# Node groups of a graph layer: one product in three split passes, one more subtraction on VectorE, statistics in another place, a normalisation with one operation less on GpSimd

## The chip, the cores and the metric

The kernel runs on one core of a Trainium2 chip. The metric is device time in microseconds (us) of one execution. TensorE is PE in the profile (its weight loads are PEld), VectorE is DVE, ScalarE is ACT, GpSimd is POOL, SyncE is SP.

## What is computed

A graph layer over 50,000 nodes with 128 features and 12,500 edges (the functions `layernorm`, `relu` and `gelu` are the usual ones, all in 32-bit floats):

```python
h0  = relu(normalise(x))                      # outer norm
xn  = layernorm(h0, g1, b1)
msg = relu(xn[src] + edge_attr)
aggr = segment_sum(msg, dst, 50000)           # aggregate table
h = (1 + eps_gin) * xn + aggr                 # z in the kernel
h = relu(h @ Wg1 + bg1) @ Wg2 + bg2           # the change is in  h @ Wg1
x2 = h0 + h
xn2 = layernorm(x2, g2, b2)                   # the change is in its place and form
f = gelu(xn2 @ Wf1 + bf1) @ Wf2 + bf2
out = x + (x2 + f)
```

## The kernel before, in words

An edge stage fills `aggregate_table`; then the node stage goes over the nodes in 98 groups of 512 rows (a tile is 128 partitions by 4 rows by 128 features). The node stage is a software pipeline: each engine has a function `period(mean, norm, gin, norm2, mlp)` that is unrolled in a fixed order, and in one turn the five names are five different groups. With `mlp` = group t, `norm2` is t+1, `gin` t+2, `norm` t+3 and `mean` t+4. Nothing reorders the instructions, so an engine's program order is the order of the code, and semaphores (`n_...`) are all that ties the engines.

What each engine does in one turn, in order:

- PE (`period` of the tensor block): transposes z(t+2) into the bank `ps_zy`; the rest of the down products of group t-1 into `ps_y` (L900 to L905); the up products of t, `up` (L890), chunks 0 and 1; the product z @ Wg1 of t+2 into `ps_a` (L936); the transposes of the result of t-1 into the same bank `ps_zy`; up chunk 2; the product with Wg2 into `ps_g` (L946, L949); up chunk 3; the first down product; the transposes of xn2(t+1) into `ps_x`.
- ACT: copies `ps_zy` to `zT` (L505); `h` (L513); `yT` (L485); the gelus (L493, L498) with `aT` (L524) and `u` (L535) between them; copies `ps_x` to `xT_hi` (L545).
- DVE: `x2` of t+1 (L735), the statistics of `u` (L740), `xT_lo` of t (L748), then two small results, `mv2` (L753) and `var12` (L759), on which POOL waits, then the statistics of x2, `raw3` and `mv3` (L765, L771), and on them `var3` (L776); the statistics of a new x (L782), `w` (L789), `z` (L815), and `y` (L724), which also frees `ps_zy`.
- POOL: `res` (L403), the two inverse roots `r12` (L411) and `r3` (L418), `nb3` (L420), `xn2` in four instructions (L426), and the low parts `hT_lo` (L394) for PE.

A product in 32-bit floats is one matmul in the code and two in the profile (x2). The up products and half of the down products are already made another way: each factor is split in a high part in the type float32r and the rest, also float32r, and three products (high by high, high by low, low by high) are added in the bank. `ps_zy` is read by ACT for the high part of z, and PE may write it again when its reader is through (`n_zT`).

Of the kernel before, what the change touches and what calls it, by code (L numbers as in the profile page):

```python
# [4 lines left out]
P = 128  # L5
TILES = 4
ROWS = P * TILES
# [36 lines left out]
def gnn_layer(nc, x, src, dst, edge_attr, g1, b1, g2, b2, eps_gin, Wg1, bg1, Wg2, bg2, Wf1, bf1, Wf2, bf2, out):  # L44
# [23 lines left out]
    with ctx:  # L68
# [38 lines left out]
        bf1_all = sb("bf1_all", [P, HC])  # L107
        wg1 = sb("wg1", [P, P])
        wg2 = sb("wg2", [P, P])
        wf1 = sb("wf1", [P, HIDDEN])  # L110
# [60 lines left out]
        r3 = sb("r3", [P, TILES])  # L171
        nb3 = sb("nb3", [P, TILES])
        zT = sb("zT", [P, ROWS])
        aT = sb("aT", [P, ROWS])
# [40 lines left out]
        n_var1, n_var2, n_w, n_r12, n_h, n_z = (sem(n) for n in ("n_var1", "n_var2", "n_w", "n_r12", "n_h", "n_z"))  # L215
        n_psz, n_zT, n_psa, n_aT, n_psg, n_x2, n_gelu_hi, n_gelu_lo = (sem(n) for n in ("n_psz", "n_zT", "n_psa", "n_aT", "n_psg", "n_x2", "n_gelu_hi", "n_gelu_lo"))
        n_raw3, n_mv3, n_var3, n_r3, n_nb3, n_xn2, n_res = (sem(n) for n in ("n_raw3", "n_mv3", "n_var3", "n_r3", "n_nb3", "n_xn2", "n_res"))
        n_psx, n_hi, n_lo, n_psh, n_gelu, n_used, n_yT, n_psy, n_y = (sem(n) for n in ("n_psx", "n_hi", "n_lo", "n_psh", "n_gelu", "n_used", "n_yT", "n_psy", "n_y"))
# [121 lines left out]
        def _(pool):  # L340
# [55 lines left out]
            def period(mean, norm, gin, norm2, mlp):  # L396
# [15 lines left out]
                if norm2:  # L412

                    g = norm2
                    pool.wait_ge(n_var3, g.done())
                    if g.low >= 1:
                        pool.wait_ge(n_xn2, g.done(back=1))
                    nc.gpsimd.tensor_tensor(r3[:, :], var3[:, :], neg_half[:, 0:TILES], ALU.pow).then_inc(n_r3, 1)  # L418
                    pool.wait_ge(n_r3, g.done())
                    nc.gpsimd.tensor_tensor(nb3[:, :], neg3[:, :], r3[:, :], ALU.mult).then_inc(n_nb3, 1)  # L420
                    pool.wait_ge(n_nb3, g.done())
                    if g.low >= 2:
                        pool.wait_ge(n_psx, g.done(back=2))
                    nc.gpsimd.nop(nofuse=True)
                    for j in range(TILES):
                        last_xn2 = nc.gpsimd.tensor_scalar(xn2[g.slot(2)][:, j, :], x2[g.slot(2)][:, j, :], r3[:, j:j + 1], nb3[:, j:j + 1], ALU.mult, ALU.add)  # L426
                    last_xn2.then_inc(n_xn2, 1)
# [8 lines left out]
        def _(act):  # L436
# [63 lines left out]
            def period(mean, norm, gin, norm2, mlp):  # L500
                if gin:
                    act.wait_ge(n_psz, gin.done())
                    if gin.low >= 1:
                        act.wait_ge(n_psa, gin.done(back=1))
                    nc.scalar.activation(zT[:, :], ps_zy[:, :], ACT.Copy).then_inc(n_zT, 1)  # L505
                if gin:
# [47 lines left out]
        def _(dve):  # L554
# [143 lines left out]
            for c in range(SPLIT):  # L698
                nc.vector.tensor_copy(wf2_hi[:, c, :], wf2[:, c, :])
            nc.vector.tensor_copy(ones[:, :], ones_f32[:, :])  # L700
            nc.vector.tensor_copy(bg2_hi[:, :], bg2_rows[:, :]).then_inc(prep, 1)
            dve.wait_ge(prep, 4)
            for c in range(SPLIT):
                nc.vector.tensor_tensor(wf2_lo[:, c, :], wf2[:, c, :], wf2_hi[:, c, :].bitcast(f32), ALU.subtract)
            nc.vector.tensor_tensor(bg2_lo[:, :], bg2_rows[:, :], bg2_hi[:, :].bitcast(f32), ALU.subtract).then_inc(prep, 1)
            dve.wait_ge(prep, 5)
# [19 lines left out]
            def period(mean, norm, gin, norm2, mlp):  # L726
# [15 lines left out]
                if mlp:  # L742
# [3 lines left out]
                    if g.low >= 1:  # L746
                        dve.wait_ge(n_psh, g.done(HC, back=1))
                    nc.vector.tensor_tensor(xT_lo[:, :], ps_x[:, :], xT_hi[:, :].bitcast(f32), ALU.subtract).then_inc(n_lo, 1)  # L748
                if norm:
                    dve.wait_ge(n_raw2, norm.done())  # L750
# [4 lines left out]
                if norm:  # L755
# [4 lines left out]
                                                   op0=ALU.mult, op1=ALU.add).then_inc(n_var2, 1)  # L760
                if norm2:

                    dve.wait_ge(n_x2, norm2.done())
                    for j in range(TILES):
                        last_raw = nc.vector.bn_stats(raw3[:, j, :], x2[norm2.slot(2)][:, j, :])  # L765
                    last_raw.then_inc(n_raw3, 1)
                if norm2:
# [58 lines left out]
        def _(pe):  # L826
# [80 lines left out]
            def mlp_rows(g):  # L907
                pe.wait_ge(n_yT, g.done())
                if g.low + 3 < GROUPS:
                    pe.wait_ge(n_zT, g.after(3).done())  # L910
                else:
                    pe.wait_ge(n_y, g.done(back=1))
                transposes(ps_zy, yT).then_inc(n_psy, 1)

            def period(mean, norm, gin, norm2, mlp):
                if gin:
# [4 lines left out]
                    elif g.low >= 1:  # L921
                        pe.wait_ge(n_zT, g.done(back=1))
                    transposes(ps_zy, flat(z[g.slot(2)])).then_inc(n_psz, 1)
# [7 lines left out]
                if gin:  # L931
                    g = gin
                    pe.wait_ge(n_zT, g.done())
                    if g.low >= 1:
                        pe.wait_ge(n_aT, g.done(back=1))
                    nc.tensor.matmul(ps_a[:, :], wg1[:, :], zT[:, :], start=True, stop=True).then_inc(n_psa, 1)  # L936
                if mlp:
# [50 lines left out]
```

## Time and profile before

| | |
|---|---|
| median of 3 runs | 1281.17 us (1278.71 to 1283.01) |
| the profiled execution | 1280.1 us, its span 1278.4 us |
| PE busy | 1108.6 us, 87% |
| PE's weight loads | 866.2 us, 68% |
| DVE busy | 1021.6 us, 80% |
| ACT busy | 900.8 us, 70% |
| POOL busy | 1124.2 us, 88% |

Busy shares are means over the span. The edge stage and the filling of the pipeline take about the first 384 us, with PE mostly idle; the node stage at full rate runs from there to about 1252 us, and the last turns take the rest. Start times and durations in a timeline are those of the records: two instructions that follow each other on an engine overlap a little there, so the distance from start to start is shorter than a duration. In the chain of work, each piece has only the time that it adds.

### The profile page before, as it was taken

To read this page: it belongs to the slowest core of one execution; us is meant where nothing else is said; L and a number is where in the kernel's file an instruction comes from. 1 tells how busy PE (TensorE), PEld (TensorE's weight loads), DVE (VectorE), ACT (ScalarE), POOL (GpSimd) and SP (SyncE) were. 2 spreads that over 40 slices of the span, in tenths; PEclk is the share of its full clock that TensorE was granted. 3 is DMA by queue.
4 is the path that set the end of the run, shared out by engine and by line. 5 is a ranking of instruction groups with operands and counts; after the bars stand their busy time and mean duration, and the time that the engine had idled before them with its cause. 6 is when DMAs were issued, how large, how long until landed. Compare 5 with 4: busy or idle time off the path is not lost.

```text
span 1278.4 us, 23593 instructions
## 1 busy us (share of the span) xinstructions
PE 1108.6 (87%) x5668; PEld 866.2 (68%) x5668; DVE 1021.6 (80%) x5029; ACT 900.8 (70%) x1967; POOL 1124.2 (88%) x1193
## 2 busy tenths in 40 slices
PE   1988874534069999999999999999999999999998
PEld 1888874534047777777777777777777777777775
DVE  3999992536078888889888898988889888888882
ACT  1333330112059989898989999999999998999985
POOL 5777888886659999999999999999999999999995
PEclk9877777666579999999999999999999999999999
DMA  8995443333312322222222222232222222222220
GB/s 298 410 355 122 74 63 49 38 39 28 28 58 75 100 75 93 82 95 80 88 87 85 90 77 98 76 100 75 101 75 100 75 95 80 83 91 83 92 76 34
DMA packets 79308, 125.30 MB, mean 98 GB/s; under 512 B 16333, under 2 KB 30285, under 8 KB 79170
## 3 DMA queue, kind: packets, MB, share of 16 engines
q1 hardware_dynamic: 58636, 105.31, 24.3%
q0 software_dynamic: 17600, 13.12, 7.4%
q10 hardware_dynamic: 2934, 5.35, 1.3%
q8 instruction: 47, 0.77, 0.3%
q14 instruction: 91, 0.75, 0.2%
HBM read 65.29 MB, written 58.46 MB: 97 GB/s over the span
## 4 chain that ended last, share of the span: by engine, by line
PE 68%; POOL 13%; DMA 10%; issue 6%; DVE 2%; SPq 1%; ACT 1%; POOLq 0%; DVEq 0%
PE ps_h L890 20%; PE ps_y L905 13%; POOL aggregate_table L378 11%; PE ps_g L949 7%; PE ps_a L936 6%; PE ps_zy L872 6%; DMA aggregate_table<-fill_rows 6%; PE ps_y L902 3%; PE ps_y L901 3%; PE ps_y L900 3%; PE ps_x L872 3%; DMA aggregate_table<-sums,where_i 3%; PE ps_g L946 2%; POOL xs L364 1%; DMA xn<-x_dram 1%
## 5 line engine op out<-in xcount | busy, mean ns | idle before, releaser
L493 ACT ACTIVATE hT<-ps_h,bf_all 128x512 f32<-128x512 f32 x392 | 270.8, 692 | 1.5 <-PE ps_h L890 1.1
L394 POOL TENSOR_TENSOR hT_lo<-hT,hT_hi 128x512 fp32r<-128x512 f32 x196 | 247.1, 1281 | 3.3 <-ACT hT_hi L498 3.3
L426 POOL TENSOR_SCALAR xn<-x,r,nb 128x128 f32<-128x128 f32 x392 | 201.5, 526 | 19.8 <-POOL nb L420 19.8
L378 POOL DMA_INDIRECT aggregate_table<-sums,where_i x100 | 161.1, 1611 | 46.4 <-issue 28.9
L905 PE MATMUL ps_y<-hT,wf 128*128 128x512 f32 x392 | 200.4, 593 | 1.3 <-ACT hT L493 1.3
L411 POOL TENSOR_TENSOR r<-var,neg_half 128x8 f32<-128x8 f32 x98 | 162.1, 1654 | 21.4 <-DVE var L759 15.8
L890 PE MATMUL ps_h<-xT_hi,wf_hi 128*128 128x512 f32 x392 | 171.8, 438 | 0.6 <-DVE xT_lo L748 0.6
L890 PE MATMUL ps_h<-xT_lo,wf_hi 128*128 128x512 f32 x392 | 155.8, 398 | 0.0
L815 DVE SCALAR_TENSOR_TENSOR z<-w,r,tab 128x128 f32<-128x128 f32 x392 | 121.3, 368 | 42.8 <-DMA tab<-aggregate_table 42.1
L890 PE MATMUL ps_h<-xT_hi,wf_lo 128*128 128x512 f32 x392 | 155.2, 396 | 0.0
L498 ACT ACTIVATE hT_hi<-ps_h,bf_all 128x512 fp32r<-128x512 f32 x196 | 134.2, 685 | 0.0
L535 ACT ACTIVATE u<-xn,neg 128x128 f32<-128x128 f32 x392 | 126.0, 413 | 9.5 <-DVE neg L804 9.5
L403 POOL TENSOR_TENSOR res<-xn,x 128x512 f32<-128x512 f32 x98 | 126.8, 1294 | 5.1 <-DVE x L735 4.8
L513 ACT ACTIVATE h<-u,r 128x128 f32<-128x128 f32 x392 | 124.7, 398 | 0.0
L900 PE MATMUL ps_y<-hT_hi,wf_hi 128*128 128x512 f32 x196 | 116.3, 593 | 0.0
L740 DVE BATCH_NORM_STATS2 raw<-u 128x6 f32<-128x128 f32 x392 | 85.4, 280 | 38.3 <-ACT u L535 37.8
L949 PEld LDWEIGHTS ps_g<-wg,aT 128*128 128x128 f32 x784 | 103.2, 192 | 11.3 <-ACT aT L524 3.0
L789 DVE SCALAR_TENSOR_TENSOR w<-u,mv,g_eps 128x128 f32<-128x128 f32 x392 | 110.0, 342 | 0.0
L949 PE MATMUL ps_g<-wg,aT 128*128 128x128 f32 x784 | 104.5, 277 | 0.9 <-ACT aT L524 0.9
L872 PE MATMUL ps_zy<-ident,z 128*128 128x128 f32 x392 | 60.1, 277 | 51.7 <-DVE z L815 51.0
L748 DVE TENSOR_TENSOR xT_lo<-ps_x,xT_hi 128x512 fp32r<-128x512 f32 x98 | 67.7, 691 | 45.2 <-ACT xT_hi L545 45.2
L936 PE MATMUL ps_a<-zT,wg 128*128 128x512 f32 x196 | 101.9, 601 | 1.4 <-ACT zT L505 1.4
(119 smaller groups left out, 2689.8 us busy)
## 6 DMA issues: line engine op xcount, KB each, us to landing
aggregate_table<-fill_rows SPq DMA_DIRECT2D x25, 1024.0 KB, 13.0
xn<-x_dram SPq DMA_DIRECT2D x98, 256.0 KB, 3.1
tab<-aggregate_table SPq DMA_DIRECT2D x98, 256.0 KB, 2.9
out_dram<-y SPq DMA_DIRECT2D x98, 256.0 KB, 2.1
attr<-edge_attr_dram ACTq DMA_DIRECT2D x20, 256.0 KB, 3.7
aggregate_table<-sums,where_i POOLq DMA_INDIRECT x100
attr<-edge_attr_dram SPq DMA_DIRECT2D x4, 256.0 KB, 3.6
xs<-x_dram,src_i POOLq DMA_INDIRECT x64, 6.2
```

The source lines that it names most:

```text
L378: nc.gpsimd.indirect_dma_start(table, bass.IndirectOffsetOnAxis(where_i[k][:, j:j + 1], 0), sums[k][:, j, :], None, compute_op=ALU.add).th ...
L394: nc.gpsimd.tensor_tensor(hT_lo[:, c, :], hT[:, c, :], hT_hi[:, c, :].bitcast(f32), ALU.subtract).then_inc(n_gelu_lo, 1)
L411: nc.gpsimd.tensor_tensor(r12[k][:, :], var12[k][:, :], neg_half[:, :], ALU.pow).then_inc(n_r12, 1)
L426: last_xn2 = nc.gpsimd.tensor_scalar(xn2[g.slot(2)][:, j, :], x2[g.slot(2)][:, j, :], r3[:, j:j + 1], nb3[:, j:j + 1], ALU.mult, ALU.add)
L493: nc.scalar.activation(hT[:, c, :], ps_h[c % 3][:, :], ACT.Gelu, bias=bf1_all[:, c:c + 1]).then_inc(n_gelu, 1)
L498: nc.scalar.activation(hT_hi[:, c, :], ps_h[c % 3][:, :], ACT.Gelu, bias=bf1_all[:, c:c + 1]).then_inc(n_gelu_hi, 1)
L872: last_t = nc.tensor.transpose(bank[:, j * P:(j + 1) * P], rows[:, j * P:(j + 1) * P], ident[:, :])
L890: last_h = nc.tensor.matmul(ps_h[c % 3][:, :], lhs[:, c * P:(c + 1) * P], part[:, :], start=(n == 0), stop=(n == 2))
L900: nc.tensor.matmul(ps_y[:, :], wf2_hi[:, c, :], hT_hi[:, c, :], start=first, stop=False)
L905: nc.tensor.matmul(ps_y[:, :], wf2[:, c, :], hT[:, c, :], start=first, stop=last).then_inc(n_used, 1)
L936: nc.tensor.matmul(ps_a[:, :], wg1[:, :], zT[:, :], start=True, stop=True).then_inc(n_psa, 1)
L949: last_g = nc.tensor.matmul(ps_g[:, j * P:(j + 1) * P], aT[:, j * P:(j + 1) * P], wg2[:, :], start=False, stop=(j == TILES - 1))
```

## The change

Three edits in the node stage:

1. z @ Wg1 is no longer one product in 32-bit floats. `wg1` is split once, ahead of the node stage, in `wg1_hi` and `wg1_lo`; ACT writes `zT_hi` (same instruction, other output type), DVE makes `zT_lo` from the bank and `zT_hi`, and PE adds three products. PE waits for `zT_lo` (`n_zlo`) where it waited for `zT` (`n_zT`), also before it writes `ps_zy` again.
2. The statistics of x2, `raw3`, stand directly behind `xT_lo` on DVE, ahead of `mv2` and `var12`.
3. `xn2` is (x2 + neg3) * r3 in place of x2 * r3 + nb3, and the product `nb3` is gone.

```diff
@@ gpsimd, period
                     nc.gpsimd.tensor_tensor(r3[:, :], var3[:, :], neg_half[:, 0:TILES], ALU.pow).then_inc(n_r3, 1)
                     pool.wait_ge(n_r3, g.done())
-                    nc.gpsimd.tensor_tensor(nb3[:, :], neg3[:, :], r3[:, :], ALU.mult).then_inc(n_nb3, 1)
-                    pool.wait_ge(n_nb3, g.done())
...
-                        last_xn2 = nc.gpsimd.tensor_scalar(xn2[g.slot(2)][:, j, :], x2[g.slot(2)][:, j, :], r3[:, j:j + 1], nb3[:, j:j + 1], ALU.mult, ALU.add)
+                        last_xn2 = nc.gpsimd.tensor_scalar(xn2[g.slot(2)][:, j, :], x2[g.slot(2)][:, j, :], neg3[:, j:j + 1], r3[:, j:j + 1], ALU.add, ALU.mult)
@@ scalar, period
-                    nc.scalar.activation(zT[:, :], ps_zy[:, :], ACT.Copy).then_inc(n_zT, 1)
+                    nc.scalar.activation(zT_hi[:, :], ps_zy[:, :], ACT.Copy).then_inc(n_zT, 1)
@@ vector, ahead of the node stage
+            nc.vector.tensor_copy(wg1_hi[:, :], wg1[:, :])
...
+            nc.vector.tensor_tensor(wg1_lo[:, :], wg1[:, :], wg1_hi[:, :].bitcast(f32), ALU.subtract)
@@ vector, period, behind the subtraction of var12's group
+                if gin:
+                    g = gin
+                    dve.wait_ge(n_zT, g.done())
+                    if g.low >= 1:
+                        dve.wait_ge(n_psa, g.done(back=1))
+                    nc.vector.tensor_tensor(zT_lo[:, :], ps_zy[:, :], zT_hi[:, :].bitcast(f32), ALU.subtract).then_inc(n_zlo, 1)
@@ tensor, period and mlp_rows
-                    pe.wait_ge(n_zT, g.after(3).done())
+                    pe.wait_ge(n_zlo, g.after(3).done())
...
-                    pe.wait_ge(n_zT, g.done())
+                    pe.wait_ge(n_zlo, g.done())
...
-                    nc.tensor.matmul(ps_a[:, :], wg1[:, :], zT[:, :], start=True, stop=True).then_inc(n_psa, 1)
+                    nc.tensor.matmul(ps_a[:, :], wg1_hi[:, :], zT_hi[:, :], start=True, stop=False)
+                    nc.tensor.matmul(ps_a[:, :], wg1_lo[:, :], zT_hi[:, :], start=False, stop=False)
+                    nc.tensor.matmul(ps_a[:, :], wg1_hi[:, :], zT_lo[:, :], start=False, stop=True).then_inc(n_psa, 1)
```

DVE in the middle of a turn, before (`raw` is the output of any statistics, and what it is made from tells which: u, x_0 or xn):

```order
L748 TENSOR_TENSOR xT_lo<-ps_x,xT_hi 128x512
L753 BN_AGGR mv<-raw 128x2 x4
L759 SCALAR_TENSOR_TENSOR var_0<-var_0,mv 128x4
L765 BN_STATS raw<-x_0 128x6 x4
L771 BN_AGGR mv<-raw 128x2 x4
L775 TENSOR_SCALAR neg<-mv 128x4
L776 TENSOR_SCALAR var<-mv 128x4
```

The same place in the changed kernel, whose lines have other numbers:

```order
L750 TENSOR_TENSOR xT_lo<-ps_x,xT_hi 128x512
L755 BN_STATS raw<-x_0 128x6 x4
L761 BN_AGGR mv<-raw 128x2 x4
L767 SCALAR_TENSOR_TENSOR var_0<-var_0,mv 128x4
L775 TENSOR_TENSOR zT_lo<-ps_zy,zT_hi 128x512
L780 BN_AGGR mv<-raw 128x2 x4
L784 TENSOR_SCALAR neg<-mv 128x4
L785 TENSOR_SCALAR var<-mv 128x4
```

Four statistics instructions moved ahead of the result that POOL waits for (`var_0`), and one subtraction of 512 columns stands ahead of the second pair of results.

PE around the product, before, with its waits:

```order
L890 MATMUL ps_h<-xT_lo,wf_hi 128x512
L936 MATMUL ps_a<-zT,wg 128x512 [waits n_aT,n_zT]
L872 MATMUL ps_zy<-ident,yT 128x128 [waits n_zT,n_yT]
```

And in the changed kernel:

```order
L899 MATMUL ps_h<-xT_lo,wf_hi 128x512
L945 MATMUL ps_a<-zT_hi,wg_hi 128x512 [waits n_aT,n_zlo]
L946 MATMUL ps_a<-zT_hi,wg_lo 128x512
L947 MATMUL ps_a<-zT_lo,wg_hi 128x512
L881 MATMUL ps_zy<-ident,yT 128x128 [waits n_zlo,n_yT]
```

One instruction became three at the same place, and all three stand behind the wait for DVE's subtraction. POOL, with its waits, before:

```order
L411 TENSOR_TENSOR r_1<-var_1,neg_half 128x8 [waits n_h,n_z,n_var2]
L418 TENSOR_TENSOR r<-var,neg_half 128x4 [waits n_xn2,n_var3]
L420 TENSOR_TENSOR nb<-neg,r 128x4 [waits n_r3]
L426 TENSOR_SCALAR xn_1<-x_1,r,nb 128x128 [waits n_nb3,n_psx]
```

And in the changed kernel:

```order
L413 TENSOR_TENSOR r_1<-var_1,neg_half 128x8 [waits n_h,n_z,n_var2]
L420 TENSOR_TENSOR r<-var,neg_half 128x4 [waits n_xn2,n_var3]
L426 TENSOR_SCALAR xn_1<-x_1,neg,r 128x128 [waits n_r3,n_psx]
```

The instruction `nb` and the wait for it are gone.

## Rows read from the trace of the kernel before

**Rows 1.** Stretch; its length; busy of PE, PEld, DVE, ACT, POOL (instructions); clock; DMA.

```profile
384.00:1252.00 868.00, 867.31 (x4237) 642.78 (x4236) 766.62 (x3743) 785.89 (x1691) 825.59 (x943) 1.00 0.26 86
```

**Rows 2.** What PE waited for in that stretch: us, times, longest.

```profile
PE ps_zy L872 <- DVE y L724: 0.7, 2, 0.4
```

**Rows 3.** Chain of work, one turn: start, us added, what.

```profile
900.32 0.86 PE ps_a L936 x2
...
908.14 1.39 PE ps_h L890 x6
909.52 0.86 PE ps_a L936 x2
```

**Rows 4.** The same chain: first and last ps_a product at the full rate.

```profile
384.77 0.86 PE ps_a L936 x2
...
1251.21 0.86 PE ps_a L936 x2
```

**Rows 5.** Timeline of DVE, one turn: start, us, instruction, idle before it.

```profile
906.11 0.69 DVE L748 TENSOR_TENSOR xT_lo<-ps_x,xT_hi 128x512 fp32r<-128x512 f32 x1 [0.41 <-ACT xT_hi L545]
906.72 0.37 DVE L753 BATCH_NORM_AGGREGATE mv<-raw 128x2 f32<-128x6 f32 x4
907.12 0.17 DVE L759 SCALAR_TENSOR_TENSOR var<-var,mv 128x4 f32<-128x4 f32 x1
907.20 0.87 DVE L765 BATCH_NORM_STATS2 raw<-x 128x6 f32<-128x128 f32 x4
908.17 0.38 DVE L771 BATCH_NORM_AGGREGATE mv<-raw 128x2 f32<-128x6 f32 x4
...
912.27 0.68 DVE L724 TENSOR_TENSOR y<-ps_zy,res 128x512 f32<-128x512 f32 x1
...
914.03 0.87 DVE L740 BATCH_NORM_STATS2 raw<-u 128x6 f32<-128x128 f32 x4 [0.48 <-ACT u L535]
915.32 0.69 DVE L748 TENSOR_TENSOR xT_lo<-ps_x,xT_hi 128x512 fp32r<-128x512 f32 x1 [0.41 <-ACT xT_hi L545]
```

**Rows 6.** Timelines of ACT (zT), PEld and PE in and after the same turn.

```profile
905.97 0.59 ACT L505 ACTIVATE zT<-ps_zy 128x512 f32<-128x512 f32 x1
...
909.13 0.42 PEld L936 LDWEIGHTS ps_a<-zT,wg 128*128 128x128 f32 x2
...
914.05 0.60 PE L872 MATMUL ps_x<-ident,xn 128*128 128x128 f32 x4
914.49 0.60 PE L872 MATMUL ps_zy<-ident,z 128*128 128x128 f32 x4
...
915.38 0.79 PE L900 MATMUL ps_y<-hT_hi,wf_hi 128*128 128x512 f32 x1
```

**Rows 7.** Timeline of POOL, one turn.

```profile
907.37 1.65 POOL L411 TENSOR_TENSOR r<-var,neg_half 128x8 f32<-128x8 f32 x1
908.98 1.01 POOL L418 TENSOR_TENSOR r<-var,neg_half 128x4 f32<-128x4 f32 x1
910.07 0.36 POOL L420 TENSOR_TENSOR nb<-neg,r 128x4 f32<-128x4 f32 x1
910.64 2.04 POOL L426 TENSOR_SCALAR xn<-x,r,nb 128x128 f32<-128x128 f32 x4 [0.20 <-POOL nb L420]
912.64 2.52 POOL L394 TENSOR_TENSOR hT_lo<-hT,hT_hi 128x512 fp32r<-128x512 f32 x2
915.12 1.29 POOL L403 TENSOR_TENSOR res<-xn,x 128x512 f32<-128x512 f32 x1
916.57 1.65 POOL L411 TENSOR_TENSOR r<-var,neg_half 128x8 f32<-128x8 f32 x1 [0.16 <-DVE var L759]
```

**Rows 8.** Timeline of DVE in a disturbed turn near 1030 us.

```profile
1029.26 0.87 DVE L782 BATCH_NORM_STATS2 raw<-xn 128x6 f32<-128x128 f32 x4 [0.75 <-DMA xn<-x_dram]
...
1031.71 2.23 DVE L815 SCALAR_TENSOR_TENSOR z<-w,r,tab 128x128 f32<-128x128 f32 x4
```

**Rows 9.** Chain of work where the pipeline fills: the first ps_a product.

```profile
357.26 2.09 PE ps_a L936 x2
```

More of the change, by code:

```diff
@@ L108, in gnn_layer @@
         wg1 = sb("wg1", [P, P])
+        wg1_hi = sb("wg1_hi", [P, P], f32r)
+        wg1_lo = sb("wg1_lo", [P, P], f32r)
         wg2 = sb("wg2", [P, P])
@@ L171, in gnn_layer @@
         r3 = sb("r3", [P, TILES])
-        nb3 = sb("nb3", [P, TILES])
-        zT = sb("zT", [P, ROWS])
+        zT_hi = sb("zT_hi", [P, ROWS], f32r)
+        zT_lo = sb("zT_lo", [P, ROWS], f32r)
         aT = sb("aT", [P, ROWS])
@@ L215, in gnn_layer @@
         n_var1, n_var2, n_w, n_r12, n_h, n_z = (sem(n) for n in ("n_var1", "n_var2", "n_w", "n_r12", "n_h", "n_z"))
-        n_psz, n_zT, n_psa, n_aT, n_psg, n_x2, n_gelu_hi, n_gelu_lo = (sem(n) for n in ("n_psz", "n_zT", "n_psa", "n_aT", "n_psg", "n_x2", "n_gelu_hi", "n_gelu_lo"))
-        n_raw3, n_mv3, n_var3, n_r3, n_nb3, n_xn2, n_res = (sem(n) for n in ("n_raw3", "n_mv3", "n_var3", "n_r3", "n_nb3", "n_xn2", "n_res"))
+        n_zlo, n_psz, n_zT, n_psa, n_aT, n_psg, n_x2, n_gelu_hi, n_gelu_lo = (sem(n) for n in ("n_zlo", "n_psz", "n_zT", "n_psa", "n_aT", "n_psg", "n_x2", "n_gelu_hi", "n_gelu_lo"))
+        n_raw3, n_mv3, n_var3, n_r3, n_xn2, n_res = (sem(n) for n in ("n_raw3", "n_mv3", "n_var3", "n_r3", "n_xn2", "n_res"))
         n_psx, n_hi, n_lo, n_psh, n_gelu, n_used, n_yT, n_psy, n_y = (sem(n) for n in ("n_psx", "n_hi", "n_lo", "n_psh", "n_gelu", "n_used", "n_yT", "n_psy", "n_y"))
@@ L748, in period @@
                     nc.vector.tensor_tensor(xT_lo[:, :], ps_x[:, :], xT_hi[:, :].bitcast(f32), ALU.subtract).then_inc(n_lo, 1)
+                if norm2:
+                    dve.wait_ge(n_x2, norm2.done())
+                    for j in range(TILES):
+                        last_raw = nc.vector.bn_stats(raw3[:, j, :], x2[norm2.slot(2)][:, j, :])
+                    last_raw.then_inc(n_raw3, 1)
                 if norm:
@@ L760, in period @@
                                                    op0=ALU.mult, op1=ALU.add).then_inc(n_var2, 1)
[L761 to L766, printed above, removed]
+                if gin:
[4 more added lines that the diff above has]
+                    nc.vector.tensor_tensor(zT_lo[:, :], ps_zy[:, :], zT_hi[:, :].bitcast(f32), ALU.subtract).then_inc(n_zlo, 1)
                 if norm2:
@@ L921, in period @@
                     elif g.low >= 1:
-                        pe.wait_ge(n_zT, g.done(back=1))
+                        pe.wait_ge(n_zlo, g.done(back=1))
                     transposes(ps_zy, flat(z[g.slot(2)])).then_inc(n_psz, 1)
```

## The prediction

> **What bounds the kernel now.** I read the views from the widest to the narrowest. The busy times of the node stage [rows 1] come first: over 868 us PE is busy for 867.31, at a granted clock of 1.00, while POOL has 825.59 (95%), ACT 785.89 (91%) and DVE 766.62 (88%). A busy PE alone does not prove a bound, because a matmul record can hold waiting time, so the second view is what PE waited for there [rows 2]: 0.7 us in all, in two places. The third is the chain of work [rows 3]: through a whole turn it never leaves PE, and from one ps_a product to the next, 900.32 to 909.52, are 9.20 us. Between the first and the last ps_a product at the full rate [rows 4] lie 866.44 us, or 94 turns, so 95 such products. What PE saves in a turn is saved in the time, as long as nobody else needs more than the new turn. The others have little room, so most of the working is about them.
>
> **Part 1, the product.** In the chain [rows 3] the product in 32-bit floats adds 0.86 us. Its replacement is three passes of the form that the up products already have, 512 columns of float32r by a 128x128 weight: six of them add 1.39 us, 0.232 each, so three take 0.695. The saving is 0.165 us a turn, and the new turn, with PE alone, 9.205 - 0.165 = 9.04 us. The neighbours don't change kind: float32r ahead, transposes behind. As bounds I take 0.14 (the passes at 0.24) and 0.17. 95 x 0.165 = 15.7 us (13.3 to 16.2).
>
> A page's rule gives another size. The Trainium skill (FP8 and Floating Point Precision, "TensorE Precision Notes") counts a true 32-bit product as four passes through the array; by that, three would cost three quarters of 0.86, which saves 0.215 a turn and 20.4 us in all. The row of six passes disagrees: 0.86 is 3.7 of its passes and not 4, and I go by the row.
>
> **Part 2, DVE.** It gets one subtraction more, `zT_lo`, of the form of `xT_lo`: one input from a bank, one from SBUF, 512 columns, 0.69 us [rows 5]. Its turn there is 9.21 us, of which it waits 0.48 for u and 0.41 for xT_hi; its own work is thus 8.32. The move gives a little back: between the statistics raw and the aggregate that reads them 0.97 us pass for 0.87 of work, and with other work between them this gap of 0.10 goes. New own work: 8.32 + 0.69 - 0.10 = 8.91 us (8.83 if the new record overlaps its neighbour as the others do, 0.61 from start to start). Against 9.04 it fits, by 0.13 to 0.21. It no longer waits for u, but arrives behind it.
>
> *Does zT_lo come in time for PE?* From the start of xT_lo at 906.11: 0.61 to the next instruction, 0.87 for the moved statistics, 0.40 for the aggregate, 0.17 for var, 0.69 for zT_lo, together 2.74, that is 908.85. Its other input is there at 906.56 (zT, 905.97 + 0.59), and the first weight load of ps_a, which would stand behind the wait, starts at 909.13 [rows 6]. Slack 0.28 us. Behind that wait stand, in PE's order, the three products, the transposes of yT and all of the next turn; so this is the tightest place of the change.
>
> *y, which frees ps_zy.* It ended at 912.95 and now ends 0.59 later (0.69 - 0.10), 913.54; the transposes that need it start at 914.49 [rows 6] less 0.17, 914.32. Slack 0.78, where it was 1.54.
>
> **Part 3, the moved statistics.** They push var12 back by 0.87, and POOL waits for it already: the row of r at 916.57 has 0.16 us of idle time before it, released by var [rows 7]. The root r12 thus starts 0.87 later behind xT_lo than now. r3 needs var3, which comes 0.59 later than now, and is covered: r12 runs for 1.65 before it. So the move by itself brings no earlier result; it gives DVE's gap of 0.10 back and moves POOL's start.
>
> **Part 4, POOL.** From the start of r3 (908.98) to xn2 (910.64) 1.66 us pass. Without nb it is r3's 1.01 and one handover of 0.20: 1.21, so 0.45 less. For the four xn2 instructions I take the time that they have, 0.51 each, since elements and operands (two columns, one value per partition) are the same and only the order of the two operations differs; the trace does not show the new form, and its bounds are in the rivals. Own work of a turn: 9.20 - 0.16 - 0.45 = 8.59, against 9.04: it fits by 0.45. And in its chain: xn2 starts at 910.64 + 0.87 - 0.45 = 911.06 and ends at 913.10; PE's transposes of it start at 914.05 less 0.17, 913.88 [rows 6]. Slack 0.78. The low parts shift by 0.42 too: the first ends near 911.06 + 2.00 + 1.26 = 914.32, its reader, the product at 915.38 less 0.17, is 0.89 behind. The saving of nb is hence worth nothing by itself; it pays for half of the move. Without it xn2 would still have 0.33 of slack.
>
> ACT has the same instructions as before and the same distances to PE. The splitting of wg1 (two small instructions on DVE) lies ahead of the node stage, beside the scatter of the edge stage on POOL, for which everybody waits: nothing.
>
> **Terms that cost.** First, disturbed turns. PE's two waits for y [rows 2] come from turns such as that at 1029 us [rows 8]: the load of x is 0.75 us late and the four z instructions take 2.23 us. PE lost 0.4 then, with 1.54 us of slack; with 0.78 I charge the difference and most of it, as DVE also has less idle time to catch up in, 0.6 for each: 1.2 us. Second, the filling of the pipeline, where nothing hides anything: the first groups go one after the other, the first product takes 2.09 us at a low clock [rows 9], and zT_lo and the moved statistics lie on the path. A product saves up to 0.5 there and three subtractions and one set of statistics cost 3 x 0.69 + 0.87 at the very most, 2.9 us; part lies beside ACT and POOL. I take 0.5 (bounds: 0.5 gained, 2.4 lost).
>
> **Sum.** 15.7 - 1.2 - 0.5 = 14.0 us. Against the profiled execution that is 1280.1 - 14.0 = 1266.1; this execution was 1.1 us below the median of the three runs, so I predict a median of 1281.2 - 14.0 = **1267.2 us**.
>
> **Rivals.**
> 1. *DVE becomes the bound.* Its own work has 0.13 us of room by the upper sum. If zT_lo, or instructions beside another operation of POOL, take 0.2 us more, the turn is 9.11 and not 9.04, the saving 95 x 0.095 - 1.7 = 7.3 us, and the time 1273.9; at 0.3 more nothing is left of the gain. It would show as PE waiting for zT_lo. For it: DVE's turns vary (z takes 1.2 to 2.2 us). Against it: the ordinary turns are all but equal, and the overlap of records speaks for 8.83. The chance is 0.12, with 0.02 of it within 0.3% of before.
> 2. *The passes are worth the quarter.* If three passes cost 3/4 of the product, 20.4 - 1.7 = 18.7 us are saved: 1262.5. This is the rule named above. The row of 1.39 for six stands against it. Chance 0.05.
> 3. *Slower: the new form of xn2 on POOL.* One place, four instructions a turn. POOL's own work of 8.59 reaches the old turn of 9.21 when each takes 0.155 us more, 0.665 in place of 0.51; from 0.68 on (0.04 us a turn over 95 turns are 3.8) the kernel is more than 0.3% slower. At 0.71 the turn would be 9.39 us and the time 95 x 0.185 = 17.6 us above before, 1298.8. For it: only that the form is not in the trace. Against it: same size, same kinds of operands, two operations both times. Chance 0.05.
> 4. *No change.* Something that the trace hides ties the turn to 9.2 us, for instance POOL, which is as busy as its waits allow, with its chain through DVE and ACT. Then PE's saving turns into a wait for xn2 and the time stays at 1279 to 1283. Against it: every slack worked out above is positive. Chance 0.04.
>
> **How the numbers follow.** A measurement of this kernel can tell about 0.3%, or 3.8 us. My forecast has a chance of 0.74, and its own range is 1264 to 1271.5 (terms at their bounds: 13.3 - 2.4 - 1.2 = 9.7 to 16.2 + 0.5 = 16.7 us saved). The range reaches one us below it, toward the quarter's 1262.5, and half a us above it, into the mild end of rival 1: 1263 to 1272. Faster: 0.74 + 0.10 + 0.05 = 0.89; within 0.3%: 0.02 + 0.04 = 0.06; slower: 0.05.
>
> **What would show it.** Part 1: in the chain three ps_a passes of 0.70 us together, and 9.04 us from one to the next. Part 2: DVE busy near 95% of a turn, no wait for u, a wait below 0.3 us for xT_hi, and PE not waiting for zT_lo. Part 4: xn2 directly behind r3 at a distance of about 1.2 us, four of it in about 2.04. POOL waits for var before r12 in each turn, about 0.4 us. The prediction is wrong if PE shows waits for zT_lo, y or xn2 of more than some 5 us in sum, or if the turn is 9.1 us or longer.

## The result, and the profile after

The changed kernel took 1271.88 us (median of 7 runs, 1271.35 to 1278.63) against 1282.42 us (7 runs, 1278.71 to 1285.89) of the kernel before in the same session: a ratio of 0.9933 with a 95% interval of 0.9918 to 0.9947, some 9 us less (the two medians alone are 10.5 us apart; here the ratio counts). Two later sessions gave 0.9920 (0.9899 to 0.9940) and 0.9943 (0.9921 to 0.9964). The forecast was 14.0 us less, a ratio of 0.9891, which lies outside each of the three intervals. So the direction was right and the size was not, by about 5 us. That 1271.88 itself lies inside the forecast's 1263 to 1272 is no hit: the kernel before took 1282.42 us beside it, not the 1281.2 from which the forecast starts.

The distance between the same event in two traces says where the microseconds are. For each trace I took the start of the first z, which opens the node stage, and the first and the last product into `ps_a` at the full rate, with 94 turns between them. The values of before are 354.2, 384.6 and 1251.1 us; those of the changed kernel are 356.6, 387.4 and 1243.0. So the node stage began 2.4 us later, the filling took 0.4 us more, the 94 turns took 855.6 us in place of 866.4, and the rest behind the last product is the same within 0.2 us. The stretch at the full rate after, the counterpart of [rows 1] (length, then busy time of PE, PEld, DVE, ACT and POOL, clock and DMA):

```profile
384.00:1242.00 858.00, 854.19 (x4334) 659.78 (x4333) 812.92 (x3850) 787.86 (x1695) 789.94 (x847) 1.00 0.26 87
```

DVE rose from 88 to 95% and POOL fell from 95 to 92%, as worked out; PE is no longer busy throughout: 3.8 us are missing. The chain of work of one turn after (start, us added, what), against [rows 3]:

```profile
704.46 0.23 PE ps_a L945
704.69 0.23 PE ps_a L946
704.92 0.23 PE ps_a L947
...
713.51 0.23 PE ps_a L945
```

The three passes add 0.70 us, and from turn to turn pass 9.05 us. 94 such turns are 851.0 us; the stretch has 855.6. The 4.6 us more are in four turns of 9.15, 9.79, 9.87 and 11.91 us, and in nothing else, since all others last 9.04 to 9.07. A turn that is longer than the ordinary one is called disturbed here. What PE waited for in the stretch, against [rows 2]:

```profile
PE ps_zy L881 <- DVE y L726: 3.8, 3, 2.6
```

An ordinary turn on DVE after, against [rows 5] (start, us, instruction, idle time before it):

```profile
818.83 0.69 DVE L750 TENSOR_TENSOR xT_lo<-ps_x,xT_hi 128x512 fp32r<-128x512 f32 x1 [0.36 <-ACT xT_hi L545]
819.43 0.86 DVE L755 BATCH_NORM_STATS2 raw<-x 128x6 f32<-128x128 f32 x4
...
820.69 0.69 DVE L775 TENSOR_TENSOR zT_lo<-ps_zy,zT_hi 128x512 fp32r<-128x512 f32 x1
...
827.88 0.69 DVE L750 TENSOR_TENSOR xT_lo<-ps_x,xT_hi 128x512 fp32r<-128x512 f32 x1 [0.36 <-ACT xT_hi L545]
```

The turn is 9.05 us with 0.36 of waiting in it, so DVE's own work is 8.69 us, less than both of my sums (8.83 and 8.91). The wait for u is gone. On POOL the same turn shows the wait for var12 in each turn (0.4 was expected), against [rows 7]:

```profile
828.14 1.29 POOL L405 TENSOR_TENSOR res<-xn,x 128x512 f32<-128x512 f32 x1
829.91 1.65 POOL L413 TENSOR_TENSOR r<-var,neg_half 128x8 f32<-128x8 f32 x1 [0.48 <-DVE var L767]
```

And this is the turn that lasted 11.91 us, timelines of DVE, POOL and PE together, the counterpart of [rows 8]:

```profile
841.43 0.87 DVE L791 BATCH_NORM_STATS2 raw<-xn 128x6 f32<-128x128 f32 x4 [1.37 <-DMA xn<-x_dram]
...
843.82 1.26 DVE L813 TENSOR_SCALAR neg<-mv 128x4 f32<-128x4 f32 x1
...
845.07 2.15 DVE L824 SCALAR_TENSOR_TENSOR z<-w,r,tab 128x128 f32<-128x128 f32 x4
...
843.79 2.49 POOL L396 TENSOR_TENSOR hT_lo<-hT,hT_hi 128x512 fp32r<-128x512 f32 x2
...
847.97 0.63 PE L881 MATMUL ps_zy<-ident,z 128*128 128x128 f32 x4 [2.64 <-DVE y L726]
```

The load of x lands 1.37 us late. Then a `neg` of 4 columns, elsewhere 0.17 us, takes 1.26, and four z take 2.15 in place of 1.2 to 1.3. On POOL the two low parts start at 843.79, 1.24 us each: the `neg` ends at 845.08, when the first of them ends. The late load thus does not cost its 1.37 us alone; it pushes DVE's instructions beside others of POOL, and there they are held, that is, they last until POOL's instruction is over, another 1.9 us in sum. Whether that is so, and why I had not seen it, is what the experiments were for.

The turn of 9.15 us has a late load too (0.64 us of waiting). The turns of 9.79 and 9.87 us have none. There DVE stands idle for 0.31 and 0.28 us before the first z, at 963.31 and 1226.76, without a wait that the profile shows ("issue"), and the last z comes 0.09 us behind the start of a low part:

```profile
963.31 2.37 DVE L824 SCALAR_TENSOR_TENSOR z<-w,r,tab 128x128 f32<-128x128 f32 x4 [0.31 <-issue]
...
964.22 2.59 POOL L396 TENSOR_TENSOR hT_lo<-hT,hT_hi 128x512 fp32r<-128x512 f32 x2
```

The last of these four z runs from 964.31 to 965.67, 1.36 us, and the first low part ends at 965.52. So 1.6 of the 4.6 us do not begin with a late load.

### The profile page after: what moved, and what is told of

It reads as the page before. It is cut to its first block, busy times and chain, and to the rows that moved or that the text cites. A ratio compares the mean times of both kernels' runs of the same rounds, so it can differ in the third digit from the quotient of the medians.

```text
span 1270.1 us, 23888 instructions
## 1 busy us (share of the span) xinstructions
PE 1089.8 (86%) x5766; PEld 877.6 (69%) x5766; DVE 1068.0 (84%) x5129; ACT 902.2 (71%) x1967; POOL 1085.9 (85%) x1095
## 4 chain that ended last, share of the span: by engine, by line
PE 66%; POOL 12%; DVE 9%; issue 7%; DMA 4%; ACT 1%; SPq 0%; DVEq 0%; POOLq 0%
PE ps_h L899 20%; PE ps_y L914 13%; POOL aggregate_table L380 10%; PE ps_g L960 7%; PE ps_zy L881 6%; PE ps_y L909 3%; PE ps_y L911 3%; PE ps_y L910 3%; PE ps_x L881 3%; DMA aggregate_table<-sums,where_i 3%; PE ps_a L945 2%; PE ps_a L946 2%; PE ps_a L947 2%; PE ps_g L957 2%; POOL xs L366 2%
## 5 line engine op out<-in xcount | busy, mean ns | idle before, releaser
L426 POOL TENSOR_SCALAR xn<-x,neg,r 128x128 f32<-128x128 f32 x392 | 198.9, 521 | 20.1 <-POOL r L420 20.1
L824 DVE SCALAR_TENSOR_TENSOR z<-w,r,tab 128x128 f32<-128x128 f32 x392 | 128.1, 384 | 40.0 <-DMA tab<-aggregate_table 39.3
L960 PEld LDWEIGHTS ps_g<-wg,aT 128*128 128x128 f32 x784 | 104.0, 194 | 10.5 <-ACT aT L524 2.4
L485 ACT ACTIVATE yT<-ps_y,bf_col 128x512 f32<-128x512 f32 x98 | 67.8, 692 | 49.8 <-PE ps_y L911 49.8
L420 POOL TENSOR_TENSOR r<-var,neg_half 128x4 f32<-128x4 f32 x98 | 99.4, 1015 | 2.8 <-DVE var L785 2.8
```

What stands on the lines that cost most here:

```text
L824: last_z = nc.vector.scalar_tensor_tensor(out=z[k][:, j, :], in0=w[:, j, :], scalar=r12[k][:, TILES + j:TILES + j + 1], in1=tab[k][:, j, : ...
L960: last_g = nc.tensor.matmul(ps_g[:, j * P:(j + 1) * P], aT[:, j * P:(j + 1) * P], wg2[:, :], start=False, stop=(j == TILES - 1))
```

## The experiments

Times are medians, and ratios are against the kernel before in the same session. "94 turns" is the distance in the profile between the first and the last `ps_a` product at the full rate.

| kernel | median us | ratio (95% interval) | ordinary turn us | 94 turns us |
|---|---|---|---|---|
| before | 1280.8 to 1284.3 | 1 | 9.20 | 866.4 |
| before_again | 1282.4 (one run) | | 9.20 | 865.3 |
| after | 1271.9 | 0.9933 (0.9918 to 0.9947) | 9.05 | 855.6 |
| after_again | 1271.4 | 0.9920 (0.9899 to 0.9940) | 9.05 | 860.8 |
| after_third | 1274.3 | 0.9943 (0.9921 to 0.9964) | 9.05 | 852.9 |
| rest_only | 1282.3 | 1.0004 (0.9992 to 1.0015) | 9.21 | 866.8 |
| split_only | 1321.3 | 1.0313 (1.0296 to 1.0331) | 9.59 | |
| no_move | 1312.6 | 1.0236 (1.0215 to 1.0258) | 9.50 | |
| zlo_first | 1279.3 | 0.9988 (0.9967 to 1.0009) | 9.05 | 860.4 |
| res_later | 1341.4 | 1.0475 (1.0457 to 1.0494) | 9.83 | |
| twice | 1298.0 | 1.0157 (1.0110 to 1.0204) | 9.31 | |
| x_first | 1267.0 | 0.9888 (0.9870 to 0.9906) | 9.05 | 851.0 |
| x_first_2 | 1267.1 | 0.9885 (0.9868 to 0.9902) | 9.05 | 852.2 |
| x_first_before | 1281.3 | 0.9996 (0.9981 to 1.0011) | 9.20 | 864.8 |
| small_two | 1291.3 | 1.0083 (1.0065 to 1.0102) | 9.13 or 9.49 | |
| small_one | 1291.5 | 1.0097 (1.0073 to 1.0122) | 9.14 or 9.48 | |
| small_stats | 1266.9 (one run) | | 9.04 | 850.3 |
| nb_kept | 1265.9 | 0.9871 (0.9844 to 0.9899) | 9.04 | 849.2 |

**Both kernels again.** Two kernels with no edit at all, for what differs from one execution to the next.

> The changed kernel once more, with nothing altered. Theory A: of the 14.0 us forecast, the turn itself gives 14.3 (9.205 to 9.053 us), and what is missing is accident of one execution: the edge stage ended 2.4 us later, and three disturbed turns cost 4.5 us. Then this execution shows a turn of 9.05 us again, but another start of the node stage (first z within 354 to 358 us) and another sum of disturbed turns (1 to 6 us), and the time is 9 to 13 us below before. Rival B: the change itself delays the edge stage and costs 4.5 us in disturbed turns each time: then both numbers come again within 0.5 us, and the time is 8 to 9 us below before.

> The kernel before, profiled a second time, with nothing altered. Theory A (the start of the node stage and the number of disturbed turns are accidents of an execution): the first z starts somewhere in 352 to 358 us, not at 354.2 again. Rival B (the changed kernel is what moved them): the first z at 354.2 within 0.5 us, and again two disturbed turns of 0.55 us each. The turn is 9.205 us by both.

> The changed kernel a third time. Theory: a turn of 9.053 us, and stalls of 3 to 11 us in sum (4.5 and 10.0 in the two profiles so far), each beginning with a load of x that lands late. Rival: a sum below 2 us, so that the missing microseconds were accident.

The instruction z of the kernel before, profiled again (count, least, median and longest in ns, first and last start):

```profile
L815 DVE SCALAR_TENSOR_TENSOR z<-w,r,tab x392: 342/354/1366, 356.7 to 1244.7; 128x128 f32<-128x128 f32 x196
```

The first z starts at 356.7 us here and at 354.2 in the first profile of the same kernel; in the changed kernel it starts at 356.6, 355.0 and 358.5. The start thus varies from one execution to the next, and no cost of the change shows in it. The 94 turns are another thing: 866.4 and 865.3 us before, 855.6, 860.8 and 852.9 after. Against the undisturbed 851.0 the changed kernel loses 4.6, 9.8 and 1.9 us, where the kernel before loses 1.2 and 0.1 (against 94 times 9.205; the second profile still has one turn of 9.75 us, as its ordinary turns are a few thousandths shorter). So the loss varies, and on the mean of the three it is 5.4 us. Rival B of the first text falls, but theory A missed as well, since 9.8 us is above the 1 to 6 that it allowed. The third profile misses its 3 to 11 us and is at its rival's bound of 2. Its execution, 1270.56 us, was among the faster of that session, whose median is 1274.3. Nor does each disturbed turn begin with a late x, as I wrote for after_third: two of the first profile and one of the second don't.

**The load of x ahead.** One edit on SyncE, in the changed kernel and in the kernel before.

```diff
+                if mean and XR <= mean.low + 1 < GROUPS:
+                    load_x(mean.after(1))
                 if mlp and mlp.low >= 1:
                     store(mlp.after(-1))
                 if mean:
                     load_tab(mean)
-                    if XR <= mean.low + 1 < GROUPS:
-                        load_x(mean.after(1))
```

> The changed kernel with one edit on SyncE: the load of the next x stands ahead of the store of y and the load of the table in each turn, where it waits for res alone and not for y, so it starts some 6 us earlier. Theory: the long stalls of PE (2.9 us in one turn at 840 us) begin with a load of x that lands late, 1.4 us after VectorE wanted it; with the load early no turn waits for x, the long stall is gone or below 1 us, and the time is 1 to 3 us below the changed kernel. Rival: what costs is the slow z instructions of those turns (2.2 us instead of 1.2), which come from code loading or another cause; then the waits for x vanish and the stalls of 0.5 to 0.8 us a piece stay, and the time falls by less than 1 us. Second rival: the load now collides with something else, and the time rises.

> The changed kernel with the early load of x, again, beside the changed kernel in the same runs. Theory (disturbed turns begin with a late x): again no turn above 9.10 us at the full rate, and 4 to 7 us below the changed kernel. Rival (the one profile without a stall was luck): stalls of 4 us or more in sum, and the same time as the changed kernel.

> The kernel before with the early load of x on SyncE alone. It has only two disturbed turns of 0.55 us in its profile, so at most 1.1 us are to be had: within 0.2% of before. Rival: the early load helps or hurts by itself, by more than 2.5 us, whatever the change.

The stretch at the full rate of x_first:

```profile
384.00:1235.00 851.00, 851.00 (x4325) 658.09 (x4325) 805.87 (x3841) 785.50 (x1689) 786.57 (x846) 1.00 0.28 87
```

PE is busy for 851.00 of 851.00 us, no turn is longer than 9.06 us, and the wait for x is in neither of the two profiles. The second one has two turns of 9.75 us, without a late x; one z in each takes 1.36 us. x_first_2 ran beside after_third: 1267.1 against 1274.3 us. In the kernel before the same edit is worth nothing that can be measured (0.9996), as expected, since PE's slack there swallowed the late loads. So the early load gives the changed kernel most of what it was missing, 14.4 us below before in place of 9: the theory holds for the turns with a late x, with a small rest that has another cause. Two things missed. The amount is one: I had expected 1 to 3 us in the first text and it was 4.5 to 7. The other is that no turn of x_first_2 was to last more than 9.10 us, and two did. They are what x_first's first rival said, slow z without a late x:

```profile
960.13 2.34 DVE L824 SCALAR_TENSOR_TENSOR z<-w,r,tab 128x128 f32<-128x128 f32 x4 [0.25 <-issue]
```

The idle time before z stands at the same two places of the node stage in each profile of the changed kernel, near 960 and 1224 us (0.18 to 0.31 us). In x_first it is there too (0.31 and 0.29 us) and costs nothing: no z there meets a low part. The kernel before has it near 600 and 645 us in both profiles and loses nothing by it. A fixed place speaks for something in the program and not for chance; what it is, no run shows.

**The change in parts.** split_only takes back the move and nb, rest_only takes back the split, no_move only the move; nb_kept is x_first with nb taken back. The edit of no_move against the changed kernel:

```diff
-                if norm2:
-                    dve.wait_ge(n_x2, norm2.done())
-                    for j in range(TILES):
-                        last_raw = nc.vector.bn_stats(raw3[:, j, :], x2[norm2.slot(2)][:, j, :])
-                    last_raw.then_inc(n_raw3, 1)
                 if norm:
                     dve.wait_ge(n_raw2, norm.done())
...
                     nc.vector.tensor_tensor(zT_lo[:, :], ps_zy[:, :], zT_hi[:, :].bitcast(f32), ALU.subtract).then_inc(n_zlo, 1)
+                if norm2:
+                    dve.wait_ge(n_x2, norm2.done())
+                    for j in range(TILES):
+                        last_raw = nc.vector.bn_stats(raw3[:, j, :], x2[norm2.slot(2)][:, j, :])
+                    last_raw.then_inc(n_raw3, 1)
```

> The split product alone: the statistics of x2 stand behind the new subtraction again, and nb is back on GpSimd. By the working of the prediction PE still sets a turn of 9.05 us, but GpSimd's own work is then 9.20 - 0.16 = 9.04 us, so it has no room left: 9.05 to 9.12 us a turn and 8 to 14 us below before. Rival (the other two edits are worth nothing): 9.05 us and the same time as the changed kernel within 0.1%. Rival (GpSimd's release of PE is late each time): PE waits for xn2 or the low parts and the turn is 9.15 us or more.

> The moved statistics and the normalisation without nb alone, with the product in 32-bit floats as before. PE keeps a turn of 9.205 us, so the time is that of before within 0.2%. Rival: GpSimd, shorter by 0.45 us a turn, was what held the turn together with PE; then the turn falls below 9.19 us and the time by more than 1.5 us.

> The changed kernel with the statistics of x2 back behind the new subtraction. The low part of z is then ready 0.87 us earlier for PE and var12 0.87 us earlier for GpSimd, and VectorE gets its gap of 0.10 us back. By the working nothing of this is on the path: turn 9.05 us, time within 0.2% of the changed kernel. Rival: the slack of 0.28 us at the product is what the disturbed turns use up; then PE's stalls fall clearly, by 2 us or more.

> The changed kernel with the early load of x (9.05 us a turn, no or two small stalls), with nb back on GpSimd: the split and the moved statistics without the third edit. By the prediction the third edit only pays for half of the move: GpSimd's own work would be 9.04 us with nb, just below the turn, and xn2 keeps 0.3 us of slack for PE, so the turn stays at 9.05 to 9.08 us and the time within 0.3% of the kernel with the early load. Rival: with var12 later by 0.87 us, GpSimd has no room for nb: PE waits for xn2 or the low parts in each turn and the turn is 9.15 us or more, 10 us or more above the kernel with the early load.

rest_only is as expected: the other two edits alone are worth nothing. The split alone is a surprise: 40 us slower than before, and 30 with only the move missing, where I had expected 8 to 14 us below before, and the time of the changed kernel. The rows of no_move, DVE and POOL:

```profile
709.71 0.75 DVE L761 SCALAR_TENSOR_TENSOR var<-var,mv 128x4 f32<-128x4 f32 x1
...
709.15 1.30 POOL L405 TENSOR_TENSOR res<-xn,x 128x512 f32<-128x512 f32 x1
```

And of split_only:

```profile
710.51 1.04 DVE L764 SCALAR_TENSOR_TENSOR var<-var,mv 128x4 f32<-128x4 f32 x1
...
710.23 1.30 POOL L406 TENSOR_TENSOR res<-xn,x 128x512 f32<-128x512 f32 x1
```

The small var12 instruction, 0.17 us in [rows 5], takes 0.75 and 1.04 us, and ends when POOL's res ends: 710.46 against 710.45, 711.55 against 711.53. All of DVE stands behind it, so DVE's work is 9.50 us and more, and DVE bounds the kernel. In the kernel before the two were already side by side. Its res in the turn of [rows 5] is this one:

```profile
905.96 1.29 POOL L403 TENSOR_TENSOR res<-xn,x 128x512 f32<-128x512 f32 x1
```

It ended near 907.25 (905.96 + 1.29), and var12 ran from 907.12 to 907.29: it came so near the end of res that being held cost it next to nothing.

The third edit, by nb_kept, carries nothing: with nb the turn is 9.04 us and the time that of x_first. PE sees xn2 later there (PEld waits for it 94 times, 0.24 us each, under running matmuls), and no time is lost.

**What holds VectorE.** Three kernels from x_first with one more small instruction on DVE directly behind xT_lo, beside POOL's res. It writes a tile that nobody reads. Each kernel has one of these three lines:

```diff
+                if mlp:
+                    nc.vector.tensor_tensor(spare[:, :], neg_half[:, 0:TILES], neg_half[:, TILES:2 * TILES], ALU.mult)   # small_two
+                    nc.vector.tensor_scalar(spare[:, :], neg_half[:, 0:TILES], -0.5, None, ALU.mult)                     # small_one
+                    nc.vector.bn_stats(spare[:, :], neg_half[:, :])                                                     # small_stats
```

> Base: the changed kernel with the early load of x (turn 9.05 us, no stall). Added on VectorE, directly behind xT_lo, where GpSimd makes res: one product of 4 columns with both inputs in SBUF, into a tile that nobody reads; alone it would cost some 0.1 us. Theory: a VectorE instruction with two SBUF inputs waits until the GpSimd instruction that runs is through (res, 1.29 us, begins 0.26 us behind xT_lo), so its record is 0.7 to 1.0 us long and ends with res; VectorE's own work rises from 8.69 by about 0.8 us and the turn to 9.4 to 9.6 us. Rival (var12 was long in the two slow kernels for another reason, a wait in its own engine's pipeline): its record is below 0.2 us and the turn stays at 9.05 us.

> The same base and place, with a product of 4 columns by a constant: one SBUF input, the form of neg and var. Theory: with one input it doesn't wait for GpSimd's res; record below 0.2 us, turn 9.05 us. Rival: this form too can be held, since a neg record in the disturbed turn at 844 us was 1.26 us long beside a low part on GpSimd; then it looks like the two-input one, a turn of 9.4 us or more.

> The same base and place, with statistics over 8 columns: one SBUF input, another kind of operation, as raw and mv. Theory and rival agree that it is not held: record near 0.2 us, turn 9.05 us. If it is held too, neither the number nor the kind of inputs matters, but the place.

The added instruction and POOL's res in the same turn, first small_two, then small_one, then small_stats:

```profile
701.22 1.17 DVE L753 TENSOR_TENSOR spare<-neg_half 128x4 f32<-128x4 f32 x1
...
701.08 1.29 POOL L406 TENSOR_TENSOR res<-xn,x 128x512 f32<-128x512 f32 x1
```

```profile
709.25 1.18 DVE L753 TENSOR_SCALAR spare<-neg_half 128x4 f32<-128x4 f32 x1
...
709.10 1.29 POOL L406 TENSOR_TENSOR res<-xn,x 128x512 f32<-128x512 f32 x1
```

```profile
702.26 0.16 DVE L753 BATCH_NORM_STATS2 spare<-neg_half 128x6 f32<-128x8 f32 x1
...
701.97 1.31 POOL L406 TENSOR_TENSOR res<-xn,x 128x512 f32<-128x512 f32 x1
```

Four columns take 1.17 and 1.18 us and end within 0.04 us of res (702.39 and 702.37; 710.43 and 710.39); the statistics run in 0.16 us beside it. So the held instruction need not have two inputs in SBUF: tensor_scalar with one is held too, and my theory for small_one was wrong, its rival right. The turns of both kernels are of two lengths, 9.13 and 9.49 us, because a held turn delays DVE, res then starts before the small instruction in one turn and behind it in the next (record 0.18 us), and so on; small_two has 45 turns of about 9.5 us and 42 of 9.1. That brought the time to 10 us above before, where I had expected a longer turn each time.

**Two other orders.** Both start from no_move. res_later puts POOL's res behind the root r12; zlo_first puts the new subtraction directly behind xT_lo, so that mv2 and var12 come 0.6 us later, with the statistics of x2 where they were before the change.

```diff
@@ res_later, gpsimd: res(t+1), r12(t+3), r3(t+1) become
+   r12(t+3), res(t+1), r3(t+1)
@@ zlo_first, vector: xT_lo, mv2, var12, zT_lo, raw3, mv3 become
+   xT_lo, zT_lo, mv2, var12, raw3, mv3
```

> The kernel with the statistics not moved (turn 9.50 us, var12 0.75 us long beside GpSimd's res), with one edit: on GpSimd res stands behind the root r12 and no longer ahead of it. Theory (the move of the statistics is worth 30 to 40 us because it takes var12 out from beside res): var12 runs 0.17 us again, VectorE's own work is back below 9.05, and the turn falls to 9.05 to 9.15 us, 25 to 30 us below the kernel that it is made from. Rival (the place of the statistics matters by itself: they come too late for r3 and xn2): GpSimd waits for var as before, xn2 is later by res, and the turn stays at 9.4 us or rises.

> The kernel with the statistics not moved (turn 9.50 us), with the new subtraction directly behind xT_lo, ahead of mv2 and var12, instead of behind them. The statistics of x2 stay where they were before the change. Theory (the move of the statistics is worth 30 us only because var12 comes behind the end of GpSimd's res): var12 now starts 1.61 us behind xT_lo, where res has ended at 1.55 in the changed kernel; its record is 0.17 us, neg3 falls behind res too, and the turn is 9.05 to 9.15 us, 25 to 30 us below the kernel that it is made from. Rival (the statistics must come early, for r3 and xn2): the turn stays above 9.3 us, with GpSimd waiting for var3 and PE for xn2.

The rows of res_later, DVE twice and POOL:

```profile
706.47 0.16 DVE L761 SCALAR_TENSOR_TENSOR var<-var,mv 128x4 f32<-128x4 f32 x1
...
708.78 0.85 DVE L784 TENSOR_SCALAR neg<-mv 128x4 f32<-128x4 f32 x1
...
708.32 1.28 POOL L413 TENSOR_TENSOR res<-xn,x 128x512 f32<-128x512 f32 x1
```

var12 is free (0.16 us), but res now stands beside neg3, which is held to its end (709.63 and 709.60), and POOL waits for DVE twice in the turn; the kernel became slower yet, 9.83 us a turn. I had looked only at the instruction that I wanted to free. And of zlo_first:

```profile
705.11 0.16 DVE L768 SCALAR_TENSOR_TENSOR var<-var,mv 128x4 f32<-128x4 f32 x1
...
703.81 1.29 POOL L405 TENSOR_TENSOR res<-xn,x 128x512 f32<-128x512 f32 x1
```

res ends at 705.10, var12 starts at 705.11, and the turn is 9.05 us, 0.45 less than in no_move, with the statistics not moved. So what the move gives is not earlier statistics but 0.79 us of other work between xT_lo and var12, until res is over. The time of 1279.3 is 33 us below no_move, more than the theory's 25 to 30, and still above the changed kernel: its 94 turns took 860.4 us, 9.4 more than undisturbed, though the profiled execution, 1275.1 us, was the fastest of the ten. DVE waits for xT_hi twice in these turns, where it does so 82 times in the changed kernel; so it has almost no room left, and single disturbed turns cost 4.0 and 2.4 us.

**How much room is left.** The subtraction made twice, the first time into a tile that nobody reads.

```diff
+                    nc.vector.tensor_tensor(spare[:, :], ps_zy[:, :], zT_hi[:, :].bitcast(f32), ALU.subtract)
                     nc.vector.tensor_tensor(zT_lo[:, :], ps_zy[:, :], zT_hi[:, :].bitcast(f32), ALU.subtract).then_inc(n_zlo, 1)
```

> The changed kernel with the subtraction of the low part made twice, the first time into a tile that nobody reads: VectorE gets 0.61 to 0.69 us more in each turn, ahead of what PE waits for. It measures how much room the change left. By the trace after, VectorE waits 0.36 us for xT_hi in a turn and its own work is 8.69 us; with 0.61 more it is 9.30 us and VectorE bounds: turn 9.25 to 9.35 us, 18 to 28 us above the changed kernel, with PE waiting for the low part of z or for y. By the upper sum of the prediction (8.91 us of own work) it would be 9.52 to 9.60 us a turn.

```profile
PEld ps_a L947 <- DVE zT_lo L777: 40.5, 93, 0.8
```

The turn was 9.31 us, as DVE's own 8.69 and 0.61 more give, and PE waited for zT_lo in each turn, 93 times. So DVE has 0.36 us of room in a turn, and 0.6 us of work more cost 24 us in the profiled execution (1296.2 against 1271.9).

## Why the prediction missed, point by point

- **What bounds the kernel**: right. PE bounds both kernels, and the bound moved with the product.
- **Part 1, the product**: right in kind, and 1.4 us too large in sum. Forecast 0.695 us for three passes and a turn of 9.04; measured 0.70 and 9.05. Over 94 turns that is 14.3 us (865.3 less 851.0), the term was 15.7: the turn fell by 0.152 us and not by 0.165. The four-pass rule of the Trainium skill, which the prediction cites (0.215 us a turn), did not come out here: by the rows three passes are 0.70 us beside 0.86.
- **Part 2, DVE**: right that it fits, and 0.14 to 0.22 us too high. Own work 8.69 us, forecast 8.83 to 8.91. zT_lo ended at 821.38 (820.69 + 0.69), 0.49 us ahead of the first weight load of ps_a at 821.87, and twice showed how much may be added. One figure is off: y's slack "where it was 1.54" is reckoned to 914.49, the new 0.78 to 914.32; on one footing it was 1.37.
- **Part 3, the moved statistics**: the numbers stood (POOL waits 0.48 us for var12, 0.4 forecast), the judgement did not. I wrote that the move gives DVE's gap of 0.10 us back and moves POOL's start. In fact the split depends on it: without it the kernel is 30 us slower than before, not 10 faster. I had the two rows that show it, var12 at 907.12 and res until 907.25, and read the second as POOL's own business. Since the change as made keeps the two apart, this error did not move the forecast; that it did not is luck.
- **Part 4, POOL**: right. Four xn2 in the new form take 2.02 us, 2.04 before, and nb is worth nothing, as nb_kept shows.
- **The term for disturbed turns is what failed.** I charged 0.6 us more for each of two, 1.2 us. Measured were 4.6, 9.8 and 1.9 us of stalls in three profiles against 1.2 and 0.1 before: 4.8 us more on the mean (5.4 less 0.6), 3.6 more than I charged. With the 1.4 us of the product that is the missing part: 14.3 - 4.8 - 0.4 = 9.1 us, where the three ratios say 8.6, 10.2 and 7.3. Late loads of x are about as frequent as before (6 and 8 waits of 2.6 and 2.8 us in sum before; 6, 9 and 5 of 3.2, 6.0 and 2.2 after). What grew is how many turns get longer and by how much: 2 and 1 turns of 0.55 us each before, 4, 7 and 2 turns after, up to 4.2 us. DVE has 0.36 us a turn to catch up instead of about 0.9, PE's slack to y is about half (y ends 0.79 us ahead of the weight load of the transposes, 1.43 before), and a late DVE meets POOL's low parts, where z is held. In the three profiles of the changed kernel, the two of before and x_first_2, 17 z start beside a low part in the full-rate stretch. Each lasts 1.35 to 1.37 us and ends 0.15 us behind it; no other z there is longer than 1 us. In [rows 8] z took 2.23 us; I took that for part of the disturbance, where it was its consequence, and I read PE's wait of 0.4 us as the loss, where the turn was 0.55 longer.
- **x_first and the forecast.** x_first, which removes the late loads alone, reaches 0.9888, and the forecast was 0.9891. This is no proof of the sum: x_first loses nothing to disturbed turns, for which the forecast had 1.2 us, and its product gives 1.4 us less; the two errors nearly cancel.
- **The filling**: 0.4 us more, 0.5 forecast. The start of the node stage, which I held constant, varies by some 4 us between executions. (PE is not mostly idle in the first 384 us, as I wrote ahead of the prediction: it is busy for 220 of them. Nothing rests on that.)
- **The rivals**: the first (DVE becomes the bound) is what happens without the move, by holding and not by DVE's own work. In the changed kernel its mechanism is absent, as PE never waits for zT_lo at the full rate and the turn is 9.05 us; that its time of 1273.9 is near the measured one is chance. The others did not occur.
- **The signs of being wrong**: the turn stayed below 9.1 us, and PE's waits for y were 3.8, 7.0 and 1.7 us in the three profiles. One of them crosses the 5 us that I had named, with the cause that I had priced too low.

The Trainium skill (SBUF — State Buffer, "Who interferes with whom") says that a VectorE instruction with two SBUF inputs contends with a GpSimd instruction that reads SBUF, and that copy, cast and tensor_scalar can contend as well, while the one that comes second is blocked until the first is through. The rows of no_move, small_two and small_one, and z beside the low parts, agree for GpSimd's operations of 512 columns with two inputs. They don't beside its other ones: in the kernel before the four z, with two SBUF inputs each, take 1.21 to 1.31 us beside xn2 and 1.13 to 1.14 where POOL is idle, w, also with two, takes 1.12 us in all beside the root r3, and neg3, a tensor_scalar, takes 0.17 us beside the root r12. There the measurement decides.

## What to carry to other kernels

When one engine's turn is shortened, ask not only whether the others fit in the new turn but which of their instructions now run side by side. A small VectorE instruction that slides beside a long GpSimd one can last nearly as long as that (1.17 us beside 1.29 here). And slack that a change uses up is paid in the turns that are disturbed, not in the ordinary ones; so look for the late transfer of the worst turn in the trace and issue it earlier. Here that costs one moved call, and 1267.0 us against 1281 to 1282 is the version that beats both kernels: the change with the load of x ahead. With nb kept it is as fast, 1265.9 us (ratios 0.9871 and 0.9888, with intervals that overlap).

## What the runs showed that I had not expected

- A VectorE instruction of 4 columns lasted 0.75 to 1.26 us, with one or two SBUF inputs, until GpSimd's instruction of 512 columns ended; bn_stats beside the same one took 0.16 us.
- The held state stays: 78 of the 94 turns last about 9.50 us in no_move and 78 about 9.60 in split_only, though DVE's own work without the hold would fit in the turn (9.50 less 0.58 is 8.92).
- What stays open: why DVE stands idle before z at two fixed places of the node stage, which is what begins the two turns of 9.75 us in x_first_2; no run tried it.
